# Cross attention with fp32 scores over a head's 64 rows, units alternating between the heads

### Which function is being tuned?

```python
q = _split_heads(xn @ Wq)
kv = xn @ Wkv
k = _split_heads(kv[..., :INNER])
v = _split_heads(kv[..., INNER:])
mem = _split_heads(memories @ Wm)
k = jnp.concatenate([k, mem], axis=2)
v = jnp.concatenate([v, mem], axis=2)
scale = DIM_HEAD ** (-0.5)
dots = jnp.einsum('bhid,bhjd->bhij', q, k) * scale
attn = jax.nn.softmax(dots, axis=-1)
out = jnp.einsum('bhij,bhjd->bhid', attn, v)
```

### Which lines change?

Queries are copied out of PSUM once, scaled, in fp32, and the split copies of queries and keys are gone from ScalarE and VectorE. A block of scores is one fp32 matmul over the 64 partitions of its head. Units alternate between the heads (unit u is head u % 2, queries u // 2). The first two units of a pair are issued together, block by block in turn; the own-value projection is issued before the last unit's transposes, and its copy out of PSUM is done by VectorE.

```diff
--- before.py
+++ after.py
@@ -146,8 +146,7 @@
-        q_dup = sb("q_dup", [P, 2, 2, S], F32R, ctx=ctx_b)
-        k_st2 = sb("k_st2", [P, 2, KEYS], F32R, ctx=ctx_b)
+        q_f = sb("q_f", [P, S], ctx=ctx_b)
...
@@ -710,31 +708,21 @@
...
                 def pt_out(i, u, chunks=(1, 2)):
                     for c in chunks:
                         a.wait_ge(b_pt, i * CHUNKS + 3 * (u + 1) + c + 1)
-                        a.activation(probT[:, u // 4, 4 * c:4 * c + 4, (u % 4) * P:(u % 4 + 1) * P],
+                        a.activation(probT[:, u % 2, 4 * c:4 * c + 4, (u // 2) * P:(u // 2 + 1) * P],
                                      ps[:, 6 + (3 * (u + 1) + c) % 2, :], ACT.Copy).then_inc(b_pt_act, 1)
 
                 def kf_out(n, c):
                     a.wait_ge(b_pk, n * 3 + c + 1 + 1)
                     a.activation(kv_f[:, c, :], ps[:, c, :], ACT.Copy).then_inc(b_kv, 1)
 
-                def k_high(n):
-                    a.activation(k_st2[0:64, 0, :], ps[0:64, 0:3, :], ACT.Copy).then_inc(b_khi_act, 1)
-
                 def q_out(n):
                     a.wait_ge(b_pq, n + 1 + 1)
-                    for h in range(2):
-                        for half in range(2):
-                            a.activation(q_dup[64 * half:64 * half + 64, h, 0, :], ps[64 * h:64 * h + 64, 3, :],
-                                         ACT.Copy, scale=DB ** -0.5).then_inc(b_hi, 1)
-
-                def vf_out(n):
-                    a.wait_ge(b_pv_ps, n + 1 + 1)
-                    a.activation(v_b[:, 0:4, :], ps[:, 5, :].rearrange("p (a n) -> p a n", a=4), ACT.Copy).then_inc(b_v_f, 1)
+                    a.activation(q_f[:, :], ps[:, 3, :], ACT.Copy, scale=DB ** -0.5).then_inc(b_q, 1)
 
                 def act_pair(i, following):
                     exp(i, 0)
+                    exp(i, 1)
                     v_out(i, 1)
-                    exp(i, 1)
                     v_out(i, 2)
                     exp(i, 2)
                     for u in range(3, UNITS):
@@ -749,19 +737,14 @@
                     pt_out(i, UNITS - 2)
                     pt_out(i, UNITS - 1, (1,))
                     if following:
-                        k_high(i + 1)
                         q_out(i + 1)
                     pt_out(i, UNITS - 1, (2,))
                     a.wait_ge(b_out, i + 1 + 1)
                     a.activation(oT[:, :], ps[:, 4, :], ACT.Copy).then_inc(b_o, 1)
-                    if following:
-                        vf_out(i + 1)
 
                 for c in range(3):
                     kf_out(0, c)
-                k_high(0)
                 q_out(0)
-                vf_out(0)
                 with a.Fori(0, B * PAIRS - 1) as i:
                     act_pair(i, True)
                 act_pair(B * PAIRS - 1, False)
@@ -996,32 +979,21 @@
                 def pt_out_dve(i, u):
                     cc = 3 * (u + 1)
                     v.wait_ge(b_pt, i * CHUNKS + cc + 1)
-                    v.tensor_copy(probT[:, u // 4, 0:4, (u % 4) * P:(u % 4 + 1) * P],
+                    v.tensor_copy(probT[:, u % 2, 0:4, (u // 2) * P:(u // 2 + 1) * P],
                                   ps[:, 6 + cc % 2, :].rearrange("p (a n) -> p a n", a=4)).then_inc(b_pt_dve, 1)
 
-                def k_out_dve(n):
-
-                    v.wait_ge(b_kv, n * 3 + 3 + 1)
-                    v.tensor_copy(k_st2[64:128, 1, :], kv_f[64:128, 0:3, :].rearrange("p a n -> p (a n)"))\
-                        .then_inc(b_khi_dve, 1)
-                    for h in (1, 0):
-                        v.wait_ge((b_khi_act, b_khi_dve)[h], n + 1 + 1)
-                        o = 64 * (1 - h)
-                        v.tensor_tensor(k_st2[o:o + 64, h, :], kv_f[64 * h:64 * h + 64, 0:3, :].rearrange("p a n -> p (a n)"),
-                                        cast(k_st2[64 * h:64 * h + 64, h, :]), ALU.subtract).then_inc(b_lo, 1)
-
-                def q_out_dve(n):
-                    v.wait_ge(b_hi, n * 4 + 4 + 1)
-                    for h in range(2):
-                        for half in range(2):
-                            v.scalar_tensor_tensor(q_dup[64 * half:64 * half + 64, h, 1, :],
-                                                   ps[64 * h:64 * h + 64, 3, :], DB ** -0.5,
-                                                   cast(q_dup[64 * h:64 * h + 64, h, 0, :]), ALU.mult, ALU.subtract)\
-                                .then_inc(b_lo, 1)
+                def own_v_out(n):
+                    v.wait_ge(b_pv_ps, n + 1 + 1)
+                    v.wait_ge(b_out, n + 1)
+                    v.tensor_copy(v_b[:, 0:4, :], ps[:, 5, :].rearrange("p (a n) -> p a n", a=4)).then_inc(b_v_f, 1)
+
+                def first_units(n):
+                    own_v_out(n)
+                    rowmax(n, 0)
+                    rowmax(n, 1)
+                    inverse_b(n, 0)
 
                 def dve_pair(i, b, following):
-                    rowmax(i, 1)
-                    inverse_b(i, 0)
                     rowmax(i, 2)
                     inverse_b(i, 1)
                     for u in range(3, UNITS):
@@ -1032,9 +1004,7 @@
                     for u in range(UNITS - 3, UNITS):
                         pt_out_dve(i, u)
                     if following:
-                        k_out_dve(i + 1)
-                        q_out_dve(i + 1)
-                        rowmax(i + 1, 0)
+                        first_units(i + 1)
                     v.wait_ge(b_y, i + 1 + 1)
                     v.wait_ge(bias_added[1], B + 1)
                     xb = x_sb[:, ds(b * TPB, TPB), :]
@@ -1042,9 +1012,7 @@
                                     xb, ALU.add).then_inc(b_x, 1)
                     v.wait_ge(b_x, i + 1 + 1)
 
-                k_out_dve(0)
-                q_out_dve(0)
-                rowmax(0, 0)
+                first_units(0)
                 with v.Fori(0, B * PAIRS - 1) as i:
                     dve_pair(i, v.snap(i // PAIRS), True)
                 dve_pair(B * PAIRS - 1, B - 1, False)
@@ -1418,11 +1386,10 @@
 
                     if u >= 2 and chunks[0] == 0:
                         pe.wait_ge(b_exp, i * UNITS + u - 2 + 1 + 1)
-                    h, qt = u // 4, u % 4
+                    h, qt = u % 2, u // 2
                     for c in chunks:
-                        for part in range(2):
-                            last = pe.matmul(ps[:, 3 * (u % 2) + c, :], q_dup[:, h, part, qt * P:(qt + 1) * P],
-                                             k_st2[:, h, c * 512:(c + 1) * 512], start=part == 0, stop=part == 1)
+                        last = pe.matmul(ps[:, 3 * (u % 2) + c, :], q_f[64 * h:64 * h + 64, qt * P:(qt + 1) * P],
+                                         kv_f[64 * h:64 * h + 64, c, :], start=True, stop=True)
                     if chunks[-1] == KC - 1:
                         last.then_inc(b_s, 1)
 
@@ -1450,16 +1417,17 @@
                         last.then_inc(b_pt, 1)
 
                 def first_scores(n):
-                    pe.wait_ge(b_khi_act, n + 1 + 1)
-                    pe.wait_ge(b_lo, n * 6 + 6 + 1)
-                    scores_b(n, 0)
+                    pe.wait_ge(b_kv, n * 3 + 3 + 1)
+                    pe.wait_ge(b_q, n + 1 + 1)
+                    pe.wait_ge(b_v_f, n + 1 + 1)
+                    pe.wait_ge(b_o, n + 1)
+                    for c in range(KC):
+                        scores_b(n, 0, (c,))
+                        scores_b(n, 1, (c,))
 
                 def pe_pair(i, following):
-                    pe.wait_ge(b_v_f, i + 1 + 1)
-                    pe.wait_ge(b_o, i + 1)
-                    scores_b(i, 1)
+                    scores_b(i, 2)
                     turn(i, -1, (1,))
-                    scores_b(i, 2)
                     turn(i, -1, (2,))
                     for u in range(3, UNITS):
 
@@ -1487,6 +1455,8 @@
                     if following:
                         project(3, wq_s, own(i + 1), (1,)).then_inc(b_pq, 1)
                     turn(i, UNITS - 2, (2,))
+                    if following:
+                        project_v(i + 1)
                     turn(i, UNITS - 1, (0, 1))
 
                     pe.wait_ge(b_pt_dve, i * 8 + 8 + 1)
@@ -1502,7 +1472,6 @@
                     last.then_inc(b_out, 1)
                     if following:
                         first_scores(i + 1)
-                        project_v(i + 1)
                     pe.wait_ge(b_o, i + 1 + 1)
                     pe.wait_ge(b_wo, i * 16 + 16 + 1)
                     for t in range(TPB):
```

More of the change, by code:

```diff
@@ L269, in build @@
         b_pq, b_pk, b_pv_ps, b_v_f = counter("b_pq"), counter("b_pk"), counter("b_pv_ps"), counter("b_v_f")
-        b_hi, b_lo, b_kv, b_vtr, b_v = counter("b_hi"), counter("b_lo"), counter("b_kv"), counter("b_vtr"), counter("b_v")
-        b_khi_act, b_khi_dve = counter("b_khi_act"), counter("b_khi_dve")
+        b_q, b_kv = counter("b_q"), counter("b_kv")
         b_s, b_max, b_exp, b_rinv, b_prob = counter("b_s"), counter("b_max"), counter("b_exp"), counter("b_rinv"), counter("b_prob")
```

### Where does the old version spend its time?

One profiled execution on the slowest core, in us unless ns is written; L12 is line 12 of the kernel. 1 busy time (PEld: TensorE's weight loads), 2 busy tenths in 40 slices (PEclk: granted clock), 3 DMA queues, 4 the chain that ended last, 5 costly groups with the idle time before them and its releaser, 6 DMA issues.

```text
span 2553.7 us, 35321 instructions
## 1 busy us (share of the span) xinstructions
PE 2108.2 (83%) x11502; PEld 1435.4 (56%) x11502; DVE 1466.5 (57%) x2142; ACT 1267.2 (50%) x2388; POOL 727.8 (28%) x779
## 2 busy tenths in 40 slices
PE   3437777757999999999999999999999997738881
PEld 2225665534566665665665665665665664537880
DVE  3877767745565565565565565555655657920005
ACT  1226666624566566566565565565665662202220
POOL 1233344324232232232232232232232320022223
PEclk8659999978999999999999999999999998859995
DMA  1000000010010110110110100100100101017882
GB/s 56 0 0 0 0 0 0 0 56 25 27 53 27 29 51 27 35 45 27 47 33 27 53 27 27 53 27 27 53 27 27 53 2 55 0 50 282 296 284 87
DMA packets 75273, 127.38 MB, mean 50 GB/s; under 512 B 7664, under 2 KB 59504, under 8 KB 69360
## 3 DMA queue, kind: packets, MB, share of 16 engines
q1 hardware_dynamic: 67088, 71.52, 8.9%
q0 software_dynamic: 8160, 55.54, 6.2%
HBM read 116.82 MB, written 10.22 MB: 50 GB/s over the span
## 4 chain that ended last, share of the span: by engine, by line
PE 64%; DVE 14%; issue 9%; ACT 6%; DMA 3%; POOL 2%; SPq 1%; DVEq 1%; POOLq 0%; ACTq 0%
PE ps L1449 14%; PE ps L1500 13%; PE ps L1424 12%; PE ps L1394 9%; ACT prob_a L651 4%; PE ps L1644 3%; DMA ys<-sorted_y 2%; DVE nmax L989 2%; PE ps L1509 2%; PE ps L1413 2%; DVE nmax_a L930 2%; PE ps L1357 2%; PE ps L1338 2%; DVE x_sb L1041 2%; PE ps L1306 1%
## 5 line engine op out<-in xcount | busy, mean ns | idle before, releaser
L520 POOL TENSOR_SCALAR prob<-prob,rinv 128x1536 f32<-128x1536 f32 x256 | 396.4, 1549 | 1083.6 <-DVE rinv L994 1083.6
L989 DVE TENSOR_REDUCE nmax<-ps 128x1 f32<-128x1536 f32 x256 | 447.4, 1749 | 192.6 <-PE ps L1424 176.5
L1424 PE MATMUL ps<-k_st,q_dup 128*128 128x512 f32 x1536 | 465.5, 422 | 51.0 <-ACT prob L702 46.3
L1449 PEld LDWEIGHTS ps<-ident,prob 128*128 128x128 f32 x3072 | 361.7, 141 | 189.0 <-issue 100.4
L1449 PE MATMUL ps<-ident,prob 128*128 128x128 f32 x3072 | 444.9, 277 | 10.4 <-ACT probT L713 8.4
L702 ACT ACTIVATE prob<-ps,nmax 128x1536 f32<-128x1536 f32 x256 | 394.5, 1541 | 82.1 <-DVE nmax L989 82.1
L713 ACT ACTIVATE probT<-ps 128x512 f32<-128x512 f32 x512 | 288.4, 595 | 170.8 <-PE ps L1449 170.0
L999 DVE COPY probT<-ps 128x512 f32<-128x512 f32 x256 | 177.0, 691 | 296.7 <-PE ps L1449 296.7
L1500 PE MATMUL ps<-probT,v_b 128*64 128x512 f32 x1536 | 344.0, 597 | 0.0
L1424 PEld LDWEIGHTS ps<-k_st,q_dup 128*128 128x128 f32 x1536 | 261.3, 190 | 123.6 <-ACT prob L702 54.1
L1500 PEld LDWEIGHTS ps<-probT,v_b 128*64 128x64 f32 x1536 | 104.5, 137 | 194.0 <-issue 188.4
(11 more groups left out here) (205 smaller groups left out, 2900.4 us busy)
## 6 DMA issues: line engine op xcount, KB each, us to landing
memT<-in_ctxT SPq DMA_DIRECT2D x32, 1024.0 KB, 5.6
wq_s<-in_b_wq SPq DMA_DIRECT2D x32, 128.0 KB, 2.2
wk_s<-in_b_wk SPq DMA_DIRECT2D x32, 128.0 KB, 2.3
wm_s<-in_b_wm SPq DMA_DIRECT2D x32, 128.0 KB, 2.8
wv_s<-in_b_wv SPq DMA_DIRECT2D x32, 128.0 KB, 5.5
wo_s<-in_b_wo SPq DMA_DIRECT2D x32, 128.0 KB, 2.0
sorted_y<-zeros SPq DMA_DIRECT2D x1, 2944.0 KB, 11.0
ys<-sorted_y SPq DMA_DIRECT2D x23, 128.0 KB, 3.1
```

Of the source, the lines that this page charges most:

```text
L520: g.tensor_scalar(prob[:, u % NPROB, :], prob[:, u % NPROB, :], rinv[:, u:u + 1], 1.0, ALU.mult, ALU.mult)\
L989: v.tensor_reduce(nmax[:, u:u + 1], ps[:, 3 * (u % 2):3 * (u % 2) + 3, :] .rearrange("p a n -> p (a n)"), AX, ALU.max, negate=True).then_i ...
L1424: last = pe.matmul(ps[:, 3 * (u % 2) + c, :], q_dup[:, h, part, qt * P:(qt + 1) * P], k_st2[:, h, c * 512:(c + 1) * 512], start=part == 0, ...
L1449: last = pe.transpose(ps[:, 6 + cc % 2, m * P:(m + 1) * P], src, ident[:, :])
```

### What were the times without the change?

| what | value |
|---|---|
| time, median of 3 runs (lowest to highest) | 2554.99 us (2553.93 to 2559.98) |
| profiled execution: its own time, its span | 2555.57 us, 2553.7 us |
| busy: TensorE, VectorE, ScalarE, GpSimd | 83%, 57%, 50%, 28% |
| chain of waits: lines 1449, 1500, 1424, 1394 (all TensorE) | 14%, 13%, 12%, 9% of the span |
| line 1424, scores: records, mean | 1536, 422 ns |
| line 1449, transposes of probabilities: records, mean | 3072, 277 ns |
| line 989, row maximum: count, mean | 256, 1749 ns |
| line 702, exp of a unit: count, mean | 256, 1541 ns |
| line 1010, rest of the keys: count, mean | 64, 1754 ns |

### Did it help?

Run time went up by 30.1%.

The kernel takes 3326.39 us (3324.25 to 3347.7, 4 runs) against 2557.48 us before (2553.93 to 2570.14, 4 runs): ratio 1.3014, 95% interval 1.2943 to 1.3084. That is 769 us more, or 24.0 us for each of the 32 pairs, and 571 us above the forecast.

The account below looks back on a forecast made before the run. TensorE was taken to bound the cross attention between the pairs' ends. 5.3 + 1.95 - 0.7 - 0.2 = 6.3 us a pair, 203 us over 32 pairs, gave about 2755 us, 8 times in 10 between 2700 and 2835.

Parts of the forecast that it names:

- Bound by TensorE between the pairs' ends: Cross attention, units 3 to 7 of a pair: TensorE is the limit, busy 14.52 of 14.52 us at full granted clock.
- The price of fp32 scores, 1.07 us more a unit: Scores of a unit: six records cost 0.18 us more each, as fp32 over 64 rows; 5.3 us a pair over five units.
- That the records keep their full-clock length: Score records in cross attention: lengths read at full granted clock, four fp32r 1.17 us and four fp32 1.88, are used throughout.
- The first two units overlap: Start of a pair: 64-row scores on different halves of the array overlap, 12 records in about 2.8 us.
- A gain of 0.7 us in a pair's start: From first scores to unit 3: about 9.9 us after the change instead of 10.61, a gain of 0.7 a pair.
- The own-value projection in the packed tail: Before the value product: the projection leaves waiting time and adds 1.95 us a pair, while small waits of 0.2 vanish there.
- The splitting of queries and keys was off the path: Before the first scores: the removed splitting was mostly idle-time work, q's last ending at 1213.98 us, TensorE reaching scores at 1217.84.

### Why was the prediction wrong?

It had the direction and missed the size: 2755 us forecast, 3326.39 measured. The main cause of the measured outcome is the loss of TensorE's clock that comes with scores using only 64 of its 128 rows: about 434 of the 769 us added (2557 to 3326). The cross attention runs through 32 pairs of heads with eight units each, a unit being 128 queries of one head. The runs share out the 769 us so:

| step | time, us | adds |
|---|---|---|
| kernel before, beside the experiments | 2556.61 | |
| new order and waits, fp32r scores over 128 rows, with their splitting | 2594.54 | 38 |
| fp32 scores over 128 rows (half of the queries' rows zeros), no splitting | 2829.39 | 235 |
| units 3 to 7 of a pair over 64 rows | 2937.75 | 108 |
| units 0 to 2 over 64 rows too: the change | 3326.39 | 389 |

**Bound by TensorE between the pairs' ends: right.** It was busy 14.52 of 14.52 us in units 3 to 7 before and 22.77 of 22.77 after, so every addition there was paid in full. (The terms of the forecast, 203 us on a kernel of 2555, add up to 2758 rather than 2755.)

**The price of fp32 scores, 1.07 us more a unit: right for the streaming, and too little for 64 rows.** With 128 rows a unit took 3.89 us against 2.90 before (14.52 / 5), 0.99 more. With 64 rows at the same clock it took 4.57. The missing term is the change between 64-row scores and 128-row transposes, 0.15 to 0.19 us each, four times a unit: 0.68 us. Two runs that differ only in the height of units 3 to 7, both at full clock, are 108 us apart.

**That the records keep their full-clock length: the step that failed.** Every duration in the forecast was read where the granted clock was 1.00, and it was taken as given that a fully busy TensorE keeps it. In one pair the clock fell to 0.50 inside unit 2 and stayed there through 43.13 us of unbroken work; the next pair did the same units in 22.77 us at 1.00. From value product to value product these two took 82.13 and 57.82 us against 47.36 before. With 57.82 us in every pair the added time would be (57.82 - 47.36) x 32 = 335 us; the other 434 of the 769 are the clock's, and the 18 pairs of 32 in which it fell make 18 x 24.3 = 437. At full clock throughout the kernel would have taken about 2892 us, which is above the stated range too, mainly by the changes of height that the forecast left out. Giving only units 0 to 2 of each pair 128 rows brought back 389 us, although it gave up the overlap of the first two units (1.6 us a pair), and the clock fell in no pair. Giving 128 rows to units 3 to 7 instead left the fall at the pair's start in 29 pairs but ended it each time within 3.7 us of the start of unit 3 (2870.9 us). So it is shown that the clock is lost at a pair's start and that 64-row work between transposes, however dense, does not bring it back, while 128-row work in its place does. That the height of the scores at the start decides is shown for the edit as a whole: with 128 rows that stretch is also fuller (92% busy and not 84%) and its longest wait shorter (0.93 us and not 1.58), and what each of these is worth was not separated.

**Idle time by itself does not explain the loss.** With fp32r scores over 128 rows in the same order TensorE was as idle at a pair's start (84% busy in both, with a longest wait of 1.33 us and not 1.58), and in the kernel before it was so too (85%, 1.47 us); in both the clock held in every pair after the first. In the very first pair, where TensorE waits 2.66 us ahead of unit 2, the clock fell with fp32 scores over 128 rows in every unit as well, and was back when unit 3 began; with 128 rows in units 0 to 2 alone it did not fall after the same wait.

The Trainium skill, "TensorE: Matmul & The Clock Gate", Part 1, says that activity is what releases the throttle. The return of the clock at the 128-row projections agrees; the 43.13 us at 0.50 with TensorE recorded busy throughout do not, and here the measurement decides: a TensorE recorded as busy throughout stayed at the lower level.

**The first two units overlap: right.** Their 12 records took 2.85 us (forecast 2.8) against 5.41 over 128 rows.

**A gain of 0.7 us in a pair's start: wrong in sign.** From first scores to unit 3 it took 10.14 us instead of 10.61, but TensorE now stands 0.98 to 1.01 us ahead of them until VectorE has copied the own values out of a PSUM bank that the second unit's scores need (0.69 us, beside ScalarE's copy of the value product out of another, 0.60). Both copies wait for the end of the value product. The sum is a loss of 0.5 us a pair.

**The own-value projection in the packed tail: right.** From the key projection to the value product took 12.67 us instead of 11.03, 1.64 more (forecast 1.95 less 0.2).

**The splitting of queries and keys was off the path: right.** With it put back in the new order, TensorE waited 0.97 us for the own-value copy, no longer than without it, and the kernel took 2594.54 us, 38 more than before.

What stays open: why the clock falls in one pair and not in the next, which runs the same instructions, and which part of the change to units 0 to 2 (the rows of their scores, or the fuller stretch with its shorter waits) is what keeps it.

### What carries over to other kernels?

In this kernel a matmul over half the array's rows cost the time of a full one unless its neighbour used the other half, and 0.15 to 0.19 us more each time it bordered on full-height work; count those borders before choosing it. Durations read at full clock hold only while the new work still earns that clock: padding the contraction with zeros to 128 rows made the changed kernel 497 us faster, though still 273 us slower than the one before. When records of untouched code grow longer in a profile, look at the granted clock stretch by stretch first.

### What did the runs show of the hardware that was not expected?

- TensorE can be recorded busy for 43.13 of 43.13 us with a granted clock of 0.50, doing 64-row fp32 scores between transposes; with 128-row scores at the same place the clock was back at 1.00 within 3.7 us in each of the 29 pairs where it had fallen.
- The added rows need no data in the queries: with zeros there (the keys' rows held data) the clock stayed at 1.00 in 31 of 32 pairs.
- A change between 64-row and 128-row work cost 0.15 to 0.19 us at full clock, as much beside two records as beside four, and beside four transposes as beside eight.
- The clock also fell in the first pair with 128-row fp32 scores, after a wait of 2.66 us; in the later pairs, where that wait was 0.93 us, it never did.
